# Two transformer blocks on one core: the static order of the work planned with new costs and delays and a clock model, with zero products in TensorE's planned waits

**Profiler page.** One profiled execution on the slowest core, in us unless ns is written; L12 is line 12 of the kernel. 1 busy time (PEld: TensorE's weight loads), 2 busy tenths in 40 slices (PEclk: granted clock), 3 DMA queues, 4 the chain that ended last, 5 costly groups with the idle time before them and its releaser, 6 DMA issues.

```text
span 307.8 us, 6240 instructions
## 1 busy us (share of the span) xinstructions
PE 273.6 (89%) x2336; PEld 155.6 (51%) x2336; DVE 209.4 (68%) x390; ACT 191.7 (62%) x301; POOL 103.5 (34%) x212
## 2 busy tenths in 40 slices
PE   8998889988999989999998877879988988997486
PEld 3585544322235524363555644747644644555386
DVE  7467979768469999877316988485645599731573
ACT  2262457876875389976874579246737866982271
POOL 6857480650001550101065130230954243331100
PEclk9995959999899999999999999799979999999869
DMA  5730000000000000000000000000000000000001
GB/s 144 218 110 0 2 0 0 3 0 2 0 2 0 2 0 0 3 1 2 0 2 0 2 0 2 0 3 3 1 2 0 2 2 2 0 13 29 1 2 38
DMA packets 5585, 4.58 MB, mean 15 GB/s; under 512 B 762, under 2 KB 5121, under 8 KB 5556
## 3 DMA queue, kind: packets, MB, share of 16 engines
q1 hardware_dynamic: 5556, 4.18, 4.9%
HBM read 3.59 MB, written 0.59 MB: 14 GB/s over the span
## 4 chain that ended last, share of the span: by engine, by line
PE 57%; POOL 12%; DVE 11%; ACT 10%; issue 6%; POOLq 0%; ACTq 0%; DVEq 0%
PE OB L1318 12%; PE banks L1358 7%; PE banks L1269 6%; PE banks L1252 6%; PE banks L1296 5%; ACT probs L931 5%; DVE negm L1103 5%; POOL rowsT L814 4%; POOL rowsT L810 3%; PE banks L1224 3%; PE banks L1215 3%; PE banks L1225 3%; PE banks L1325 2%; DVE hn L1043 2%; POOL rowsT L812 2%
## 5 line engine op out<-in xcount | busy, mean ns | idle before, releaser
L1103 DVE TENSOR_REDUCE negm<-banks 128x2 f32<-128x1024 f32 (+2 forms) x112 | 124.9, 1142 | 40.2 <-PE banks L1280 20.9
L931 ACT ACTIVATE probs<-banks 128x1024 f32<-128x1024 f32 (+1 forms) x112 | 104.7, 968 | 32.1 <-PE banks L1296 25.2
L1318 PE MATMUL OB<-probs,V 128*10 128x512 f32 (+3 forms) x512 | 56.3, 526 | 2.1 <-POOL probs L844 1.8
L1269 PE MATMUL banks<-KS,QS 54*128 54x512 bf16 (+3 forms) x256 | 42.7, 356 | 7.3 <-DVE negm L1103 3.4
L1296 PE MATMUL banks<-QS,KS 56*128 56x512 bf16 (+3 forms) x256 | 39.0, 344 | 4.6 <-ACT probs L931 2.2
L844 POOL TENSOR_SCALAR_AFFINE_SELECT probs<-probs 128x512 f32<-128x512 f32 x32 | 22.7, 713 | 46.6 <-ACT probs L931 46.4
L1252 PE MATMUL banks<-identb,rowsT 128*128 128x128 bf16 x384 | 32.0, 236 | 5.9 <-POOL rowsT L814 3.1
L1252 PEld LDWEIGHTS banks<-identb,rowsT 128*128 128x128 bf16 x384 | 24.8, 106 | 17.5 <-issue 14.8
L835 POOL CAST rowsT<-negm 128x16 bf16<-128x16 f32 x16 | 4.9, 307 | 77.6 <-DVE negm L1103 77.5
L1269 PEld LDWEIGHTS banks<-KS,QS 54*128 54x128 bf16 x256 | 11.4, 94 | 35.7 <-issue 11.3
L1296 PEld LDWEIGHTS banks<-QS,KS 56*128 56x128 bf16 x256 | 11.0, 94 | 33.6 <-issue 14.9
(11 more groups left out here) (128 smaller groups left out, 435.7 us busy)
## 6 DMA issues: line engine op xcount, KB each, us to landing
X<-in_x SPq DMA_DIRECT2D x2, 288.0 KB, 3.5
out<-X SPq DMA_DIRECT2D x8, 72.0 KB, 1.6
xh<-in_L_cond_W_ada SPq DMA_DIRECT2D x2, 216.0 KB
xh<-in_L_cond_Wa SPq DMA_DIRECT2D x1, 432.0 KB
at<-in_L_cond_W_fc SPq DMA_DIRECT2D x1, 288.0 KB
xh<-in_L_cond_W SPq DMA_DIRECT2D x1, 288.0 KB
w_fc<-in_L_cond_W_fc SPq DMA_DIRECT2D x1, 288.0 KB
w_fc<-in_L_cond_W SPq DMA_DIRECT2D x1, 288.0 KB
```

The source lines that it names most:

```text
L931: nc.scalar.activation(e, s, ACT.Exp, scale=SCALE).then_inc(bank_free[BANK[item]], 1)
L1103: nc.vector.tensor_reduce(m, s, AX.X, ALU.max, negate=True).then_inc(bank_free[BANK[item]], 1)
L1269: ins = nc.tensor.matmul(o[:, i * w:(i + 1) * w], QS[b][rows, h // 2 + pair, qt * P:(qt + 1) * P], KS[b][rows, h // 2 + pair, 0:w], start= ...
L1318: ins = nc.tensor.matmul(OB[CT * j:CT * j + VW, q0:T], V[b][:, kt, h + j, :], probs[:, kt % 2, j, q0:T], start=(kt == 0), stop=(kt == NT - 1))
```

**Starting point.**

| | us |
|---|---|
| median of 3 runs (306.44, 308.70, 309.07) | 308.7 |
| the profiled execution, its own time | 309.5 |
| its span, first to last instruction | 307.8 |
| PE busy | 273.6 (89%) |
| DVE busy | 209.4 (68%) |
| ACT busy | 191.7 (62%) |
| POOL busy | 103.5 (34%) |
| mean granted TensorE clock | 0.95 |

**Reference program.**

```python
# block 0 (block 1 the same with causal softmax and silu)
ada = silu(c) @ W_ada + b_ada                 # shift, scale, gate for attention and MLP
h = layernorm(x) * (1 + scale_msa) + shift_msa
x = x + gate_msa * (softmax(q k^T / 3) v @ W_proj + b_proj)      # q, k, v = h @ W_qkv + b_qkv
h = layernorm(x) * (1 + scale_mlp) + shift_mlp
x = x + gate_mlp * (gelu(h @ W_fc1 + b_fc1) @ W_fc2 + b_fc2)
```

**Change tried.** No tensor instruction of the computation is added or removed. `plan()` gets other durations, other delays, other priorities, and a model of the array's clock, so that the order on every engine and the assignment of banks may differ; and `fill` items may come anywhere in the kernel.

```diff
-WEIGHTS = ([("acol", 0, 1), ("wsplit", 0, 1), ("wsplit", 1, 1), ("acol", 1, 0), ("acol", 1, 1)]
-           + [("agate", l, b) for l in range(L) for b in range(B)])
+WEIGHTS = ([("acol", 0, 1), ("agate", 0, 0), ("agate", 0, 1), ("wsplit", 0, 1), ("wsplit", 1, 1),
+            ("acol", 1, 0), ("acol", 1, 1), ("agate", 1, 0), ("agate", 1, 1)])
...
-    cost = {"acol": (950, 350), "agate": (980, 370), "v": (980, 310), "proj": (980, 370), "fc2": (1230, 220)}
+    cost = {"acol": (1340, 270), "agate": (1340, 440), "v": (985, 300), "proj": (1010, 370), "fc2": (1230, 230)}
...
-              ("acol", 0, 1): 20000, ("agate", 0, 0): 30000}
+              ("acol", 0, 1): 16500, ("agate", 0, 0): 16500, ("acol", 1, 0): 23000}
...
-                add(stream, "POOL", item, 3700, ("DVE", item), 30000)
+                add(stream, "POOL", item, 3150, ("DVE", item), 28000)
...
-            add(stream, "POOL", item, 3500, ("ACT", item))
+            add(stream, "POOL", item, 2900, ("ACT", item))
...
-            add("side", "DVE", item, 1500 * size + 200, loaded.get(item, 0),
+            add("side", "DVE", item, 1060 * size + 400, loaded.get(item, 0),
...
-                add("side", "DVE", item, (1500 if r else 1070) * size, ("ACT", item))
+                add("side", "DVE", item, (1600 if r else 1070) * size + 130 * (size < 1), ("ACT", item))
...
-            add("side", "ACT", item, 960 * size, ("PE", item), *mlp)
+            add("side", "ACT", item, 870 * size + 90, ("PE", item), *mlp)
...
-                add("split", "POOL", ("split", l, b, p), 5600 if p else 2600, ("DVE", ("qk", l, b, NT - 1)))
+                add("split", "POOL", ("split", l, b, p), 6450 if p else 3050, ("DVE", ("qk", l, b, NT - 1)))
...
-        add("shift", "POOL", ("msplit", g), 700, ("DVE", last_max(g)))
+        add("shift", "POOL", ("msplit", g), 520, ("DVE", last_max(g)))
...
-                    add("gather", "POOL", ("tri", g, t), 800, ("ACT", ("scores", g, u)))
+                    add("gather", "POOL", ("tri", g, t), 600, ("ACT", ("scores", g, u)))
...
-HOLD = {'attend': 5, 'max': 4, 'shift': 2}
+HOLD = {'attend': 4, 'max': 5, 'shift': 2}
...
-HASTE = {'head': (8000, 0, 18000, 0), 'tail': (0, 0, 0, 0), 'gather': (-7000, 0, 0, 0), 'shift': (7000, 0, 5000, 0)}
-HANDOVER = 160
+HASTE = {'head': (0, -21000, 1000, 9000), 'tail': (0, 0, -3000, 0), 'gather': (-5000, 0, 1000, 0), 'shift': (0, -3000, 0, 0)}
+HANDOVER = {"PE": 225, "ACT": 180, "DVE": 150, "POOL": 190}
...
-READING = {'weights': 5000, 'side': 300000, 'strips': 0, 'shift': 5000, 'gather': 5000}
+READING = {'weights': 60000, 'side': 60000, 'strips': 20000, 'shift': 60000, 'gather': 300000}
...
-FILL_FROM, FILL_BELOW, FILL_SHARE, FILL_NS, AROUND, FILL_UNTIL = 500, 0.6, 0.8, 216, 1700, 40000
+FILL_FROM, FILL_SHARE, FILL_UNTIL = 450, 0.7, 330000
+SPAN, ENOUGH, FULL = 3413, 0.4, 0.6
+WORK = {"pv": 0.87, "acol": 0.03, "agate": 0.42, "max": 0.75, "scores": 0.8, "hT": 0.62, "aT": 0.62}
...
+            idle_from = max([free["PE"], OPENED] + [left_at(old) for old in olds])
+            if item[0] != "pv" and start < FILL_UNTIL:
+                n = clock.fill(idle_from, start)
+                if n:
+                    order["PE"].append(("fill", n, item))
+            ns = clock.run(start, cost[engine, item], item, mode(item) != last)
...
+class Clock:
...
+        self.used = {n: SPAN for n in range(int(OPENED // SPAN) + 1)}
...
+    def slow(self, at):
...
+        n = int(at // SPAN)
+        return n > 0 and self.used.get(n - 1, 0) < ENOUGH * SPAN
...
+    def run(self, start, ns, item, change):
...
+        ns = ns * (2 if self.slow(start) else 1) + (SWITCH if change else 0)
+        self.note(start, ns, WORK.get(item[0], 0.95) * ns / (2 if self.slow(start) else 1))
+        return ns
...
+    def fill(self, start, end):
...
+        n = int(end // SPAN)
+        if all(self.used.get(i, 0) > FULL * SPAN for i in range(int(start // SPAN), n + 1)) or end - start < FILL_FROM:
+            return 0
+        each = 427 if self.slow(start) else 216
+        count = int((FILL_SHARE if start > 30000 else 0.92) * (end - start) // each)
+        if count:
+            self.note(start, count * each, count * 213)
+        return count
```

More of the change, by code:

```diff
@@ L205, in steps @@
         elif kind == "split":
-            add("side", "ACT", item, 1400, ("ACT", ("qk", l, b, NT - 1)))
-            add("side", "DVE", item, 1300, ("DVE", ("qk", l, b, NT - 1)))
+            add("side", "ACT", item, 1430, ("ACT", ("qk", l, b, NT - 1)))
+            add("side", "DVE", item, 1000, ("DVE", ("qk", l, b, NT - 1)))
         elif kind == "aT":
@@ L260, in steps @@
         add("gather", "PE", ("o", g), 450, ("ACT", ("oT", g)))
-        add("gather", "DVE", ("o", g), 560, ("PE", ("o", g)))
+        add("gather", "DVE", ("o", g), 510, ("PE", ("o", g)))
     return out
@@ L332, in chain_from @@
             else:
-                urgency[top] = cost[top] + HANDOVER * 0 + max([urgency[x] for x in behind.get(top, [])], default=0)
+                urgency[top] = cost[top] + max([urgency[x] for x in behind.get(top, [])], default=0)
                 stack.pop()
@@ L342, in plan, with left_at @@
     bank, before, holder = {}, {}, [(None, None)] * BANKS
-    began, last = [], "all"
+    last = "all"
+    def left_at(item):
+        end = done.get((reader_of(item), item))
+        return None if end is None else end + HANDOVER[reader_of(item)]
+    clock = Clock()
     while any(at[q] < len(items) for q, items in queues.items()):
@@ L357, in plan @@
                     else:
-                        ends.append(done.get(follow, inf) + HANDOVER)
+                        ends.append(done.get(follow, inf) + HANDOVER[follow[0]])
                 start = max([free[engine], *ends])
@@ L364, in plan @@
                     need = 2 if item[0] in PAIRED else 1
-                    left = [None if i is None else done.get((reader_of(i), i)) for i, _ in holder]
+                    left = [None if i is None else left_at(i) for i, _ in holder]
                     holds = [s == stream and i is not None and (t is None or t > start)
@@ L378, in plan @@
                             continue
-                        start = max(start, mine[over - 1] + HANDOVER)
-                    when = [0 if i is None else inf if t is None else t + HANDOVER for (i, _), t in zip(holder, left)]
+                        start = max(start, mine[over - 1])
+                    when = [0 if i is None else inf if t is None else t for (i, _), t in zip(holder, left)]
                     at_best, k0 = min((max(when[n:n + need]), -max(when[n:n + need]) + sum(when[n:n + need]), n)[::2]
@@ L394, in plan @@
         at[engine, stream] += 1
-        change = SWITCH if engine == "PE" and mode(item) != last else 0
-        free[engine] = done[engine, item] = start + change + cost[engine, item]
-        order[engine].append(item)
         if engine == "PE":
+            olds = {holder[n][0] for n in k if holder[n][0]}
+            idle_from = max([free["PE"], OPENED] + [left_at(old) for old in olds])
[4 more added lines that the diff above has]
+            ns = clock.run(start, cost[engine, item], item, mode(item) != last)
             last = mode(item)
-            olds = {holder[n][0] for n in k if holder[n][0]}
-            began.append((start, free[engine], item, max([done[reader_of(old), old] for old in olds], default=0)))
             if k:
@@ L405, in plan, with __init__, note @@
                 holder[n] = (item, stream)
-    order["PE"] = filled_in(order["PE"], began)
+        else:
+            ns = cost[engine, item]
+        free[engine] = done[engine, item] = start + ns
+        order[engine].append(item)
     return order, bank, before
[L410 to L427, removed]
+class Clock:
+    def __init__(self):
+        self.used = {n: SPAN for n in range(int(OPENED // SPAN) + 1)}
+    def slow(self, at):
+        n = int(at // SPAN)
+        return n > 0 and self.used.get(n - 1, 0) < ENOUGH * SPAN
+    def note(self, start, ns, work):
+        while ns > 0:
+            n = int(start // SPAN)
+            here = min(ns, (n + 1) * SPAN - start + 1e-6)
+            self.used[n] = self.used.get(n, 0) + work * here / ns
+            work -= work * here / ns
+            start, ns = start + here, ns - here
+    def run(self, start, ns, item, change):
[11 more added lines that the diff above has]
+        return count
 ORDER, BANK, BEFORE = plan()
```

**Predicted.** TensorE was taken as the bound, with its half-clock time and waits to win. From the profiled 309.5 us: - 1.7 - 1.3 - 1.0 - 2.0 - 1.0 + 0.5 = 303.0 us, range 297.5 to 311.5.

**After the run.** Run time went down by 3.2%.

298.1 us median (296.9 to 299.2, 4 runs) against 308.3 before (306.4 to 309.1): a ratio of 0.968, 95% interval 0.961 to 0.974, 10.2 us less. The profiled execution took 299.0 us, its span 297.3; the lines of its engines' code are numbered 33 higher (`max` is L1302, `scores` L1329, `pv` L1351, `fc2` L1391, zero products L1212). Executions over 1.5% above the fastest of their kernel count as a slower state and are left out of the ratios and of the medians and ranges given (one of e1, at 315.7 us, three of e2, one each of e4, e7 and e10).

The account below looks back on a forecast made before the run.

Parts of the forecast that it names:

- HOLD: Bank limit and two swapped numbers: limits of 4 and 5 admit the same, no plan changes, worth nothing.
- The last block: Zero products in hn waits keep the clock up at 290.7 us, so first-half fc1 takes 2.4, not 4.1 us: -1.7.
- The fall at 24.5: Opening: agate items and zero products in the split wait likely keep the clock up: -1.3 us, between -2.1 and 0.
- The other falls: Falls at 38.2, 75.7, 195.2, 225.9, behind bank waits or pv: one half-length fall less, -1.0 us.
- POOL's split: Split costs corrected to 3050 and 6450 ns, other work fills PE's waits for pieces: -2.0 us, between -3.2 and 0.
- The order at large: Other costs, HANDOVER, READING and HASTE reorder ready items, affecting 10.8 us of bank waits: -1.0 us.
- Zero products that cost: Where the plan's wait doesn't occur, each zero product costs 216 ns in full: +0.5 us, between 0 and +3.2.
- signs of being wrong: Middle falls unchanged or gone, PE waiting over 3 us for (1, 0)'s split, or zero products running before ready items.
- Rival A: Layer border, split of (1, 0): lower HASTE for its head starves PE, slower at 312.6 us; chance 0.15.
- Rival B: Whole kernel: the order gives nothing, waits only move, two clock terms are left, 307.7 us; chance 0.22.
- Rival C: Whole kernel: clock stays up nearly everywhere for 8 us, plus POOL's 2.0 and the order's 1.0, 298.5 us; chance 0.13.
- Rival D: POOL cuts beside DVE gate steps cost 3.2 us each; one more 306.2, two more 309.4 us; chance 0.05.

Follow-up runs that it names:

- e1: Changed kernel with FILL_UNTIL back at 40000, so without its 28 zero products after 40 us; 301.0 us, ratio 0.981 to the kernel before.
- e2: Kernel before with FILL_UNTIL at 330000, giving 25 more zero products, all in the last block; 304.7 us, ratio 0.991.
- e4: Changed kernel with HASTE and READING of the kernel before, costs, delays and clock model new; 308.5 us, ratio 1.003 to the kernel before.
- e7: Changed kernel with POOL's split planned at 2600 and 5600 ns again; 305.6 us, ratio 0.992 to the kernel before.
- e10: Changed kernel with one HANDOVER delay of 160 ns for all engines, as before; 306.7 us, ratio 1.005 to the kernel before.
- e3: Changed kernel with all HASTE numbers at 0, READING kept; 299.1 us, ratio 0.974 to the kernel before.
- e5: Kernel before with HASTE and READING of the changed kernel, old costs and delay kept; 311.4 us, ratio 1.014.
- e6: Kernel before with HASTE all zero and the changed kernel's READING, old costs and delay kept; 317.0 us, ratio 1.029.
- e9: Changed kernel with HASTE and READING found by a random walk for the earliest planned end; 297.0 us, ratio 0.966 to the kernel before.
- e12: Changed kernel with HASTE and READING from a longer random walk for the earliest planned end; 294.7 us, ratio 0.964 to the kernel before.
- e8: Changed kernel with one zero product ahead of every fourth scores item, 28 in all; 304.4 us, ratio 0.988 to the kernel before.

**Why the prediction was right, and where it was small.**

The direction and the range held, and most of the terms had the right sign; the size was 5.7 us against a median of 308.7, and 10.2 came. The sum itself ran against the profiled execution: 6.5 us forecast, 10.5 measured (309.5 to 299.0). By its steps:

- HOLD: right. With the two numbers put back, the changed planner gives the same list and banks, item for item.
- The last block, -1.7: right, 11.6 to 9.9 us, by the mechanism named. e2's trace has the same 1.7 us with nothing else changed, and e1's profile lost 2.2 there.
- The fall at 24.5, -1.3: wrong. The trade of `acol` for `agate` moved the fall from 24.5 to 26.5 and from 38.2 to 33.3; half clock before 45 us is 13.6 us in both profiles. The `acol` items of layer 1, moved to 31.0 and 32.8 us, stand right ahead of the long one. (e1, with the same list up to there, had 6.8 us, so single executions differ here.)
- The other falls, -1.0: the term that was mis-sized. All three short ones went from the profile, 3 x 1.7 = 5.1 us of PE. PE's busy time in the middle bears that out: 3.7 us less, with 1.3 us of zero products added. The prediction held that zero products can't reach falls behind bank waits, and took from that that they would mostly stay. Only 6 zero products stand between 40 and 260 us, and e1 without them had one fall there, not three, so it wasn't the zero products that removed them all. Whether it was the shorter waits of the new order isn't shown: e2, with the order of before, also lost two of the three in its profile.
- POOL's split, -2.0: 3.2 us of waits became 1.6. Right.
- The order at large, -1.0: the bank waits fell by 1.3 us as forecast, but all of PE's idle time in the middle by 5.3; with POOL's 1.6 taken off too, 2.4 us came out of other waits that no term had, the longest of them 1.5 us behind a row maximum at 37.8 us. The step that failed is "No row gives a price for a new order": it priced a plan by its largest rows of waits one by one and set the clock apart. The planner could have given the price, as the table above shows: both lists timed by the new numbers are 10.1 us apart, and without the clock only some 3.
- Zero products that cost, +0.5: about right, 1.3 us at most in the middle.

Of its own signs of being wrong one came: the falls in the middle are gone in the profile, where two or three were expected. 28 zero products stand after 40 us, just under the 30 to 45 expected; PE waits 1.6 us for POOL's pieces, where it was to be under 1.5.

Rival A, a starved border at the split of (1, 0), didn't occur: between 150 and 165 us PE has no wait over 0.37 us, where the split now runs from 153.1 to 162.5. Rival B falls with e1 and e3. Rival C gave the time, 298.5, but not by its mechanism, so that it is closer than the forecast is luck: it had the clock at 1.0 nearly everywhere for 8 us, and 13.6 us at half clock are still there; what it lacked was the idle time. Rival D: `pv` waits 1.8 us for cuts, as before, in four pieces in place of one, and the mean of a cut fell from 713 to 660 ns. Its mechanism is there. One cut of the changed kernel fell beside gate steps:

```profile
183.50 1.27 DVE L1181 SCALAR_TENSOR_TENSOR U<-U,xh 128x512 f32<-128x512 f32 x2
184.17 1.10 POOL L877 TENSOR_SCALAR_AFFINE_SELECT probs<-probs 128x512 f32<-128x512 f32 x1 [1.10 <-ACT probs L964]
```

It ran beside them for 0.60 us (to 184.77) and took 1.10 in place of the usual 0.63, that is 0.50 more once they had ended. The cut of before at 191.62 ran beside them for 1.59 of its 2.09 us, which leaves 0.50 again. That agrees with the port lock of the Trainium skill ("SBUF — State Buffer", "Who interferes with whom"), though no experiment moved a cut to test it.

Left open: how the opening could keep its clock (every profile here has half clock before 50 us, from 3.4 us in e4 to 13.6 in before and in the changed kernel, and more in e5 and e6); why the short falls of the middle went; and how much of the 7 us is due to each corrected cost, to the delays, to the model of the clock and to READING.

**What to carry to other kernels.**

A list that engines follow strictly in turn is only as good as the durations and delays it was planned from, here with the clock as one of them: compare the planner's own end with the measured one first. To price a new list, time the old and the new one by the same, best numbers; here that gave 10.1 us of 10.2, while the prediction's sum over rows gave 6.5. Priorities came second, but they count: from the same numbers the plans of e3 and e4 lie 9 us apart on the chip, and the planner saw 6 of them. Whether a search that lowers the planned end by another 3 to 4 us carries over is likely from e9 and e12 and not settled. Zero products paid 1.7 us in the last block, in waits for data ahead of a dense stretch; where TensorE is the bound they cost their full time (e8).

**What the hardware showed that I hadn't expected.**

One program with one order has a ladder of times, and the rungs go with the mean granted clock: the changed kernel ran 296.9 and 297.2 us at 0.988, 299.0 and 299.2 at 0.977. 0.011 of 297 us is 6.5 us more at half clock, and 2.1 us of time. In the kernel before, beside e1 to e4, they are 306.0 and 306.1 us at 0.960 and 307.6 to 309.6 at 0.950. So the amount of half clock differs from run to run with the same instructions, and a single profile can show a fall that the next run hasn't; e1's profile had 6.8 us of half clock in the opening where the changed kernel's, with the same list up to there, had 13.6.
